# A two-layer graph network on one core: less work on GpSimd, fp16 parts for layer one's sums, another order of the same steps

## The diff under test

- GpSimd no longer makes `away` and `x_minus_1`. ScalarE's look at the adjacency, which was a relu with a running sum, becomes an exponential of -200 times the adjacency, written as bf16 `unmask` (one where the entry is zero); TensorE multiplies it by minus the large diagonal. The minus one of the second elu goes into the bias matmul and into `x2`'s maximum, `max(v, -1) + min(exp(v + 1), 1) + x`, and `q2` reads `x_in`.
- `neg_mean` is gone: GpSimd subtracts the mean itself. `var_eps` is made on GpSimd ahead of the power, in both layer norms.
- Layer one's `h` is scaled by 4096 and split in two fp16 parts. The mask stays fp32r, and `agg1` reads its upper half words as fp16 with a stride of two (1.875 where the mask is one); `w_root1` and `w_rel1` are scaled back once.
- The degrees are also copied to a row of counts, and the final look at the kinds sums zeros and ones in a few small instructions more.
- The four engines' steps and the DMA queue's stand in lists written out, in another order.

```diff
             def rstd2_of(b):
+                pool.wait_ge(s_mv2, b + 1)
+                nc.gpsimd.tensor_scalar(var_eps2[b % 2][:], mean_var2[b % 2][:, :, 1], LN_EPS,
+                                        1.0 / (H_SCALE * H_SCALE), ALU.add, ALU.mult).then_inc(s_vareps2, 1)
+                pool.wait_ge(s_vareps2, b + 1)
+                nc.gpsimd.tensor_tensor(rstd2[b % 2][:], var_eps2[b % 2][:], minus_half[:],
+                                        ALU.pow).then_inc(s_rstd2, 1)
...
-            def away_of(b):
-                    nc.gpsimd.tensor_scalar(away[b % 4][:], mask[b % 4][:].bitcast(F32), 1.0, -1.0,
-                                            ALU.mult, ALU.add).then_inc(s_away4, 1)
...
-            def x_minus_1_of(b):
-                    nc.gpsimd.tensor_scalar(x_minus_1[b % 2][:], x_in[b % 4][:], 1.0, -1.0,
-                                            ALU.mult, ALU.add).then_inc(s_xm1, 1)
...
-                    nc.scalar.activation(above_1[:], adj_in[b % 2][:, tiles, :], ACT.Relu,
-                                         bias=minus_one[:, 0:1],
-                                         accum_out=above_sums[:, 2 * b + half:2 * b + half + 1]
+                nc.scalar.activation(unmask[b % 4][:, tiles, :], adj_in[b % 2][:, tiles, :], ACT.Exp, scale=-200.0,
+                                     accum_out=zeros_ones[:, 2 * b + half:2 * b + half + 1]
...
-            def ln_inputs2_of(b):
-                    nc.vector.tensor_scalar(neg_mean2[b % 2][:], mean_var2[b % 2][:, :, 0], -1.0, None, ALU.mult)
-                    nc.vector.tensor_scalar(var_eps2[b % 2][:], mean_var2[b % 2][:, :, 1], LN_EPS,
-                                            1.0 / (H_SCALE * H_SCALE), ALU.add, ALU.mult).then_inc(s_lnin2, 1)
...
-                    aggregate(gnn_a, (h_hi[b % 2], h_lo[b % 2]), mask[b % 4], s_agg1)
+                aggregate(gnn_a, (h_hi[b % 2], h_lo[b % 2]), mask[b % 4][:].bitcast(F16)[:, :, 1:2 * NODES:2], s_agg1)
...
+                nc.vector.tensor_scalar(zeros_ones[:, ones_of:ones_of + TILES], gnn_a[:, 0:2 * TILES:2], 0.0, None,
+                                        ALU.add)
```

VectorE's list, one step of it before and after (`s` is the step, `b` the batch of `min` after):

```diff
-                mask_of(s - 1); out_of(s - 5, 0); min_of(s - 4, 0); q2_of(s - 3); bias_of(s - 4, 0)
-                x2_of(s - 3); stats2_of(s - 3); mean_var2_of(s - 3); ln_inputs2_of(s - 3); agg1T_of(s - 2)
-                min_of(s - 4, 1); out_of(s - 5, 1); stats1_of(s); bias_of(s - 4, 1); a1T_of(s - 2)
-                y1T_of(s - 2); out_of(s - 5, 2); mean_var1_of(s); h3_lo_of(s - 3); min_of(s - 4, 2)
-                y1_lo_of(s - 2); bias_of(s - 4, 2); min_of(s - 4, 3); bias_of(s - 4, 3); g3T_lo_of(s - 3)
-                h3T_lo_of(s - 3); ln_inputs1_of(s); agg2T_of(s - 2); deg_of(s - 1); out_of(s - 5, 3)
-                inv_deg_of(s - 1); h_lo_of(s - 1)
+            stats1_of(7); min_of(3, 0); bias_of(3, 0); mask_of(6); q2_of(4); x2_of(4); stats2_of(4)
+            mean_var2_of(4); out_of(2, 0); agg1T_of(5); min_of(3, 1); bias_of(3, 1); mean_var1_of(7)
+            out_of(2, 1); min_of(3, 2); a1T_of(5); y1T_of(5); h3_lo_of(4); out_of(2, 2); h_lo_of(6); y1_lo_of(5)
+            bias_of(3, 2); h3T_lo_of(4); g3T_lo_of(4); min_of(3, 3); agg2T_of(5); deg_of(6); out_of(2, 3)
+            inv_deg_of(6); bias_of(3, 3)
```

More of the change, by code:

```diff
@@ L86, in build @@
         z1 = ring("z1", 2, [TILES, DIM])
-        h_hi = ring("h_hi", 2, [TILES, DIM], F32R)
-        h_lo = ring("h_lo", 2, [TILES, DIM], F32R)
+        h_hi = ring("h_hi", 2, [TILES, DIM], F16)
+        h_lo = ring("h_lo", 2, [TILES, DIM], F16)
         deg = ring("deg", 2, [TILES])
@@ L213, in _, with load_x, load_adj @@
         def _(sp):
[L214 to L226, removed]
-            def transpose_of(b, t):
[L229 to L234, removed]
+            def load_x(b):
+                if b >= 4:
+                    sp.wait_ge(s_q2, b - 3)
+                    sp.wait_ge(s_z1, b - 3)
+                sp.dma_start(x_in[b % 4][:], x_tiles[b]).then_inc(s_x[b % 4], 16)
+            def load_adj(b, t):
+                if b >= 2:
+                    sp.wait_ge(s_mask, b - 1)
+                    sp.wait_ge(s_unmask[t // 2], b - 1)
+                sp.dma_start(adj_in[b % 2][:, t, :], adj_tiles[b][:, t, :]).then_inc(s_adj[b % 2], 16)
+            def transpose_of(b, t):
+                sp.wait_ge(s_probhi, tile_no(b, t) + 1)
+                sp.wait_ge(s_problo, tile_no(b, t) + 1)
+                if b >= 1:
+                    sp.wait_ge(s_value, tile_no(b - 1, t) + 1)
+                sp.dma_start_transpose(probT[t][:], prob_parts[t % 2][:]).then_inc(s_probT[t], 16)
             def store(b):
-                if here(b):
-                    sp.wait_ge(s_y, TILES * (b + 1))
-                    sp.dma_start(out_tiles[b], y_out[b % 2][:]).then_inc(s_out[b % 2], 16)
+                sp.wait_ge(s_y, TILES * (b + 1))
+                sp.dma_start(out_tiles[b], y_out[b % 2][:]).then_inc(s_out[b % 2], 16)
             load_x(0)
@@ L246, in _ @@
                 load_adj(1, t)
[L248 to L261, removed]
+            load_x(2); load_adj(2, 0); load_adj(2, 1); load_x(3); load_adj(2, 2); load_adj(2, 3); load_adj(3, 0)
@@ L347, in step @@
[L347 to L360, removed]
+                pool.wait_ge(s_mv1, b + 1)
+                nc.gpsimd.tensor_scalar(var_eps1[b % 2][:], mean_var1[b % 2][:, :, 1], LN_EPS,
+                                        1.0 / (H_SCALE * H_SCALE), ALU.add, ALU.mult).then_inc(s_vareps1, 1)
@@ new lines, in rstd1_of @@
+                pool.wait_ge(s_vareps1, b + 1)
+                nc.gpsimd.tensor_tensor(rstd1[b % 2][:], var_eps1[b % 2][:], minus_half[:],
+                                        ALU.pow).then_inc(s_rstd1, 1)
+            def z1_of(b):
+                if b >= 2:
+                    pool.wait_ge(s_hlo, b - 1)
+                    pool.wait_ge(s_zT, b - 1)
+                pool.wait_ge(s_x[b % 4], arrivals(b, 4))
+                pool.wait_ge(s_rstd1, b + 1)
+                for t in range(TILES):
+                    last = nc.gpsimd.tensor_scalar(z1[b % 2][:, t, :], x_in[b % 4][:, t, :],
+                                                   mean_var1[b % 2][:, t, 0:1], rstd1[b % 2][:, t:t + 1],
+                                                   ALU.subtract, ALU.mult)
+                last.then_inc(s_z1, 1)
@@ new lines, in rstd2_of @@
+            def rstd2_of(b):
+                pool.wait_ge(s_mv2, b + 1)
[4 more added lines that the diff above has]
+                                        ALU.pow).then_inc(s_rstd2, 1)
+            def z2_of(b):
+                if b >= 1:
+                    pool.wait_ge(s_h3lo, b)
+                pool.wait_ge(s_x2, b + 1)
+                pool.wait_ge(s_rstd2, b + 1)
+                for t in range(TILES):
+                    last = nc.gpsimd.tensor_scalar(z2[:, t, :], x2_kept[:, b, t, :],
+                                                   mean_var2[b % 2][:, t, 0:1], rstd2[b % 2][:, t:t + 1],
+                                                   ALU.subtract, ALU.mult)
+                last.then_inc(s_z2, 1)
@@ new lines, in prob_lo_of @@
+            def prob_lo_of(b, t):
+                if t >= 2:
+                    pool.wait_ge(s_probT[t - 2], 16 * (b + 1))
+                elif b >= 1:
+                    pool.wait_ge(s_probT[t + 2], 16 * b)
+                pool.wait_ge(s_probhi, tile_no(b, t) + 1)
+                nc.gpsimd.tensor_tensor(prob_parts[t % 2][:, NODES:2 * NODES], prob[t % 2][:],
+                                        prob_parts[t % 2][:, 0:NODES], ALU.subtract).then_inc(s_problo, 1)
+            rstd1_of(0); z1_of(0); rstd1_of(1); z1_of(1); rstd1_of(2); z1_of(2); rstd2_of(0); z2_of(0)
@@ L513, in _ @@
-            for s in range(BATCHES + 3):
-                step(s)
+                act.wait_ge(s_zT, b + 1)
+                if b >= 1:
+                    act.wait_ge(s_root1, b)
+                nc.scalar.activation(hT[:], gnn_c[:], ACT.Relu).then_inc(s_hT, 1)
+            def h_hi_of(b):
+                act.wait_ge(s_z1, b + 1)
+                if b >= 2:
+                    act.wait_ge(s_agg1, b - 1)
+                nc.scalar.activation(h_hi[b % 2][:], z1[b % 2][:], ACT.Relu).then_inc(s_hhi, 1)
@@ new lines, in unmask_of @@
+            def unmask_of(b, half):
+                tiles = slice(half * TILES // 2, (half + 1) * TILES // 2)
+                act.wait_ge(s_adj[b % 2], TILES * arrivals(b, 2))
+                if b >= 4:
+                    act.wait_ge(s_score, TILES * (b - 3))
+                nc.scalar.activation(unmask[b % 4][:, tiles, :], adj_in[b % 2][:, tiles, :], ACT.Exp, scale=-200.0,
+                                     accum_out=zeros_ones[:, 2 * b + half:2 * b + half + 1]
+                                     ).then_inc(s_unmask[half], 1)
@@ new lines, in t4_of @@
+            def t4_of(b, t):
+                n = tile_no(b, t)
+                act.wait_ge(s_score, n + 1)
+                if n >= 2:
```

(228 more changed lines are left out.)

866 lines of the change are left out of this document (364 added, 502 removed).

## What the kernel has to compute

```python
h = jnp.maximum(_layernorm(x), 0.0)                    # x: (16, 512, 128), adj: (16, 512, 512) int32
mask = (adj == 1).astype(x.dtype)                      # the other mask is (adj == 1) & (adj != 1): empty
deg = jnp.maximum(mask.sum(axis=1), 1.0)[..., None]
def conv(x, w_rel, w_root, b):
    agg = jnp.einsum('bij,bid->bjd', mask, x) / deg
    return x @ w_root + b + agg @ w_rel[1]
h = elu(conv(h, w_rel1, w_root1, b1))
h = elu(conv(h, w_rel2, w_root2, b2))
x = x + h
h = jnp.maximum(_layernorm(x), 0.0)
e_k = leaky_relu(einsum('bid,bjd->bij', h * a_k, h), 0.2)
scores = where(adj == 1, e_0, -9e15)                   # kinds 2, 3, 4 take e_1, e_2, e_3
out = x + einsum('bij,bjd->bid', softmax(scores), h)
```

## Where the time went without the edit

| | before |
|---|---|
| median of 3 runs | 339.04 us |
| the profiled execution's own time | 337.52 us |
| its span | 335.4 us |
| busy PE, DVE, ACT, POOL over the span | 286.5, 281.9, 233.5, 238.1 us |
| busy PE, DVE, ACT, POOL from 150 to 200 us | 46.14, 47.93, 39.45, 41.86 us of 50 |
| granted TensorE clock from 50 to 300 us | 1.00 |
| `neg_mean` and `var_eps` of layer norm one, DVE, x16 each | 2.6 and 2.7 us |
| `neg_mean` and `var_eps` of layer norm two, DVE, x16 each | 15.5 and 2.5 us |
| `away` and `x_minus`, POOL, x16 each | 36.9 and 9.9 us |

### Its profile

How to read it: one execution, slowest core, us unless ns; L and a number is a source line. 1 busy time by engine, 2 the same in 40 slices (tenths; PEclk the granted TensorE clock), 3 DMA queues, 4 the chain that set the end, 5 groups by cost and what they waited for, 6 DMA issues and landing times.

```text
span 335.4 us, 7418 instructions
## 1 busy us (share of the span) xinstructions
PE 286.5 (85%) x2205; PEld 222.1 (66%) x2234; DVE 281.9 (84%) x880; ACT 233.5 (70%) x402; POOL 238.1 (71%) x263
## 2 busy tenths in 40 slices
PE   8668597989898989989898989898998989996563
PEld 8436374868686767768685868676777768675343
DVE  4645678999999999999999999999999988885541
ACT  1623447877786978868687878796887878573750
POOL 3612557787879696978878787969697983838250
PEclk9898989999999999999999999999999999996985
DMA  7914014566574838375666756593746346173454
GB/s 201 323 49 149 0 32 128 125 116 157 109 189 95 207 77 209 84 185 124 166 149 156 156 112 175 103 214 72 174 89 145 92 85 106 37 121 72 88 110 112
DMA packets 95036, 42.71 MB, mean 127 GB/s; under 512 B 69906, under 2 KB 86804, under 8 KB 94996
## 3 DMA queue, kind: packets, MB, share of 16 engines
q1 hardware_dynamic: 93696, 41.96, 54.1%
q10 hardware_dynamic: 1300, 0.27, 0.4%
HBM read 21.24 MB, written 4.19 MB: 76 GB/s over the span
## 4 chain that ended last, share of the span: by engine, by line
PE 46%; DVE 28%; issue 15%; DMA 5%; ACT 3%; POOL 1%; DVEq 1%; SPq 1%; POOLq 0%; ACTq 0%
PE gnn_b L865 10%; PE gnn_c L921 5%; DVE mask L565 5%; DVE stats L682 4%; DVE x_kept L673 3%; PE score_ps L980 3%; PE value_ps L996 3%; PE value_ps L1001 3%; PE value_ps L998 3%; DMA probT<-prob_parts 3%; PE gnn_a L965 3%; DVE agg1T L620 3%; DVE agg2T L657 3%; DVE q L666 3%; PE gnn_b L929 2%
## 5 line engine op out<-in xcount | busy, mean ns | idle before, releaser
L344 POOL TENSOR_TENSOR prob_parts<-prob,prob_parts 128x512 f16<-128x512 f32 x64 | 74.8, 1169 | 32.2 <-ACT prob_parts L489 31.9
L298 POOL TENSOR_SCALAR z<-x_in,neg_mean,rstd 128x128 f32<-128x128 f32 x64 | 53.9, 853 | 0.8 <-POOL rstd L287 0.8
L483 ACT ACTIVATE prob<-score,exp_bias 128x512 f32<-128x512 f32 x64 | 46.3, 723 | 3.2 <-DVE exp_bias L751 2.6
L740 DVE CUSTOM_DVE_ANT_0 score<-score_ps,t 128x512 f32<-128x512 f32 x64 | 43.5, 679 | 4.5 <-ACT t L474 4.3
L489 ACT ACTIVATE prob_parts<-score,exp_bias 128x512 f16<-128x512 f32 x64 | 45.7, 715 | 1.8 <-DMA probT<-prob_parts 1.7
L996 PE MATMUL value_ps<-h_hi,probT 128*128 128x130 f16 x256 | 37.6, 226 | 10.1 <-DMA probT<-prob_parts 6.9
L287 POOL TENSOR_TENSOR rstd<-var_eps,minus_half 128x4 f32<-128x4 f32 x16 | 16.2, 1014 | 40.3 <-DVE var_eps L588 40.3
L474 ACT ACTIVATE t<-score_ps 128x512 f32<-128x512 f32 x64 | 38.1, 596 | 8.7 <-PE score_ps L986 7.3
L980 PE MATMUL score_ps<-h3T_hi,g3T_hi 128*128 128x512 f32 x64 | 37.8, 591 | 1.8 <-DVE h3T_lo L718 1.8
L996 PEld LDWEIGHTS value_ps<-h_hi,probT 128*128 128x128 f16 x256 | 25.5, 100 | 18.3 <-issue 10.0
L409 ACT ACTIVATE above<-adj_in,minus_one 128x1024 bf16<-128x1024 int32 x32 | 36.7, 1146 | 1.4 <-DMA adj_in<-in_adj 1.4
(11 more groups left out here) (97 smaller groups left out, 792.6 us busy)
## 6 DMA issues: line engine op xcount, KB each, us to landing
adj_in<-in_adj SPq DMA_DIRECT2D x64, 256.0 KB, 3.2
x_in<-in_x SPq DMA_DIRECT2D x16, 256.0 KB, 4.4
out<-y_out SPq DMA_DIRECT2D x16, 256.0 KB, 3.3
probT<-prob_parts SPq DMA_TRANSPOSE x64, 3.1
w_root_sb<-in_L_gnn_w_root ACTq DMA_DIRECT2D x2, 64.0 KB, 3.1
w_rel_sb<-in_L_gnn_w_rel ACTq DMA_DIRECT2D x2, 64.0 KB, 4.1
a_cols<-in_L_gnn_a ACTq DMA_DIRECT2D x4, 0.5 KB, 6.5
b_rows<-in_L_gnn_b ACTq DMA_DIRECT2D x2, 0.5 KB
```

Of the source, the lines that this page charges most:

```text
L298: last = nc.gpsimd.tensor_scalar(z1[b % 2][:, t, :], x_in[b % 4][:, t, :], neg_mean1[b % 2][:, t:t + 1], rstd1[b % 2][:, t:t + 1], ALU.add ...
L344: nc.gpsimd.tensor_tensor(prob_parts[t % 2][:, NODES:2 * NODES], prob[t % 2][:], prob_parts[t % 2][:, 0:NODES], ALU.subtract).then_inc(s_p ...
L483: nc.scalar.activation(prob[t % 2][:], score[n % 3][:], ACT.Exp, scale=-1.0, bias=exp_bias[b % 2][:, t:t + 1]).then_inc(s_prob, 1)
L740: nc.vector.tensor_tensor_reduce(out=score[n % 3][:], in0=score_ps[n % 3][:], in1=t4[t % 2][:], scale=-SLOPE, scalar=3e38, op0=ALU.add, op ...
```

## Expected

It took a TensorE-VectorE round trip per batch, 18.11 us, as the bound. VectorE's relief leaves TensorE's 16.7 us as floor, a round 17.3 us; 0.8 us over 15 rounds is 12 us, so 339 - 12 = 327 us, range 316 to 337.

## Timing with the edit

Slower: a run takes 2.1% more time than it did.

The changed kernel takes 347.41 us, the median of 4 runs (343.97 to 351.34), beside 339.26 us before (338.25 to 339.58, 4 runs): 1.021 times the time before, with a 95% interval of 1.011 to 1.031. It is slower; that it is so by a full 2% the interval leaves open. The runs spread over 7 us; the four of before beside them lie within 1.3 us. The profiled execution took 343.97 us with a span of 341.8 us, which is 6.4 us over the span before.

What follows compares the result with a forecast made beforehand.

Steps and rivals of the forecast that it cites:

- GpSimd loses `away` and `x_minus`: GpSimd's list: loses 2.9 us a round, gains two small instructions; it didn't set the round before.
- the old loop: One round trip between TensorE and VectorE per batch, from one start of agg2 to the next, 18.11 us.
- The part on VectorE: VectorE loses both neg_mean and both var_eps, 1.46 us a round, adds a 0.15 us copy; falls to 16.1 us.
- The sum: Whole kernel: TensorE's 16.7 us becomes the floor, a round takes 17.3 us; 339 - 12 gives 327 us.
- The two terms of the sum: Rounds: 0.8 us less over 15 rounds, 12 us; filling and draining: plus or minus little.
- TensorE's idle time: In each round: half of it stays beside TensorE's 16.7 us floor, so a round takes 17.3 us.
- The other way to a slower kernel: VectorE's h_lo ahead of y1_lo: agg2 1.18 us later, rounds 0.4 us longer, 345 us; slower had chance 0.08.
- The ends: Filling and draining: plus or minus little; the final count adds under 1 us.
- The final count: At the kernel's end: adds under 1 us.
- fp16 parts: Layer one's matmuls on TensorE: same 512 columns streamed, so at most 0.2 us a round gained.

## Review

### Why the prediction was wrong

**The main cause.** The prediction was 327 us, faster, and the kernel took 347.41 us, 1.021 times the time before (1.011 to 1.031). What failed is one step: that GpSimd loses `away` and `x_minus`, 2.9 us a round, gains two small instructions, and so does not set the round. The step put the rewritten normalization at nothing. The change wrote it on GpSimd as subtract, multiply instead of add, multiply, and for 128x128 fp32 the first pair takes a median of 795 to 806 ns and the second 450. There are eight such instructions in a batch's round, so GpSimd gained about 8 x 0.35 = 2.8 us a round, which is nearly all that the removal of `away` and `x_minus` had freed. With add put back and nothing else changed, the changed kernel took 326.4 us, 21.0 us less; in a pair on one chip, both with the first mask moved forward, it was 345.8 us with subtract and 326.2 us with add. With subtract put into the kernel before, and nothing else changed, that one went from 339.1 to 361.4 us. Swapping the two operations makes the rows wrong by twice the mean, but the values are not what sets the time: the kernel before computes right rows with add at 450 ns, the changed one wrong rows with add at 448 to 452, and subtract is slow with right rows (795 to 806) and with wrong ones (790 to 794). The operation is the cause, then, and neither the strided mean column nor the order of the lists is.

**Why it reached the end of the kernel.** GpSimd's total busy time hardly changed (238.1 us before, 237.0 after), and at 83% in the middle of the run it doesn't look like a bound. But all eight normalizations stand on a closed loop: the second `z`, then ScalarE's `h3_hi` and exponentials, then GpSimd's low parts, the first `z`, the root, and the second `z` of the next batch. That loop takes 17.96 us in the changed kernel, against the 18.11 us of the TensorE and VectorE loop before. A part of the 17.96 us is blocking: four `z` of layer norm one took 4.41 us from 157.62 us on, where four at the median take 3.2, while VectorE's mask ran from 159.52 to 160.75 us. The prediction named the old loop and asked what would shorten it; it did not add up the new list of GpSimd with what it waits for. With the two small instructions at the 0.2 us that each measured, its terms take GpSimd from 15.2 us a round to 12.7; it was busy for 14.9.

**The part on VectorE was right in direction, and its number by luck.** The prediction took VectorE from 17.4 to 16.1 us a round. In the changed kernel it fell to 42.72 us in 50, or 15.3 us a round. Besides the removed instructions (23.3 us over the run), layer one's `h_lo` fell from 1182 to 680 ns and layer two's from 1243 to 692, which the prediction had not counted. Each has two inputs in SBUF. Layer two's now begins when GpSimd is idle, because it waits for ScalarE's `h3_hi`, which follows the end of the second `z`; layer one's begins at 153.03 us, just ahead of a GpSimd instruction at 153.23, and it is that one which is long now (1.50 us). This goes with the Trainium skill, SBUF — State Buffer, section Who interferes with whom: a VectorE instruction with two SBUF inputs contends with a GpSimd instruction that reads SBUF, one in a 2-port mode with any, and the engine that issues later blocks. The trace of the kernel before agrees in one more place, where a `neg_mean` of four elements took 1.04 us and ended 0.02 us after a GpSimd instruction; that it ran in a 2-port mode no row shows. With add put back `h_lo` is as short (684 and 690 ns), but `q` went from 689 to 1420 ns beside GpSimd, and VectorE is at 47.41 us in 50, or the forecast 16.1 us a round: two changes of blocking that nobody forecast nearly cancel.

**The sum fits the kernel without the slow operation, in part by luck.** The prediction said that TensorE would become the bound, with a round of 17.3 us and 327 us in all. With add put back TensorE was busy for 49.7 of 50 us, the round was 16.98 us and the time 326.4 us, so the mechanism was right there. The two terms of the sum were not: of the 1.13 us that the round lost, 0.8 had been forecast, since TensorE's idle time was not half kept but nearly gone; from the first `agg2T` to the last the profile is 14.8 us shorter, not 12. At the ends it lost 3.4 us, where next to nothing had been forecast. That the two misses cancel is luck.

**The other way to a slower kernel was the wrong one.** The prediction feared that `h_lo`, now ahead of `y1_lo`, would make `agg2` late and lengthen the round by 0.4 us. With add put back the order is the same and the round is 16.98 us, so that order costs nothing of this size.

**The ends were mis-sized.** They were put at little more than zero, and under 1 us for the final count. In the profile the first `agg2T` came 3.5 us later and the stretch after the last one was 2.4 us longer. The first mask stands behind the statistics of batch one, whose x landed at 11.5 us, and starts at 12.60 us, where it started at 9.25 before; the reciprocal degrees come 2.8 us later (14.86 against 12.04). The other 0.65 us are lost after them: the two matmuls of `w_root1`, 1.92 us from 16.00, now stand ahead of the first sum over neighbours, and stood behind it before; and the granted clock from 16 to 19 us was 0.50, where it was 0.85. No run separates these two. With the mask moved ahead of the statistics it started at 8.70 us, but the reciprocal degrees and the first `agg2T` came only 1.6 us earlier, since they waited for other things, and the time, 345.8 us, could not be told from 347.4. In the draining, the last `z` took 3.1 us where it took 1.7. The final count was sized right: from the last reciprocal on, its six small VectorE instructions included, it is 1.9 us where it was 1.1 with two small ones.

**fp16 parts.** The matmuls of layer one's sums went from 403 to 392 ns in the record for the low part, from 429 to 404 ns for the high part, and their weight loads from 197 to 98 ns. At four matmuls of each a round that is about 0.14 us of TensorE's record, within the 0.2 us that the prediction allowed; it was not run by itself.

**What stays open.** The profile of the changed kernel is 6.4 us longer than before, the medians differ by 8.2 us. Its four runs spread over 7 us; with add put back the spread is 0.7 us. The spread of the kernel before depends on the occasion: 1.3 us beside the changed kernel, 6.9 us beside the experiments. With the first mask moved forward, still with subtract, one round of 20.9 us was seen to start from an adjacency tile that landed 1.13 us late for the mask, after which VectorE and GpSimd blocked each other and GpSimd stood idle for 2.83 us. That this also makes the long runs of the changed kernel itself is likely, and not shown: its one profile, of the shortest of its four runs, has no such round. A kernel that keeps the change but makes the negated mean and adds it, with right rows, was not run.

### What to carry to other kernels

When an instruction on GpSimd is rewritten to save one elsewhere, price the new form from a row of exactly that pair of operations; "the same shape, the same number of operations" is not a price. Check a relieved engine by adding up its new list around the loop that it closes with the others, since an engine at 83% busy can set the round. A negated mean made on VectorE for 0.16 us when unblocked can be cheaper than a subtraction made four times on GpSimd at 0.35 us more each.

### What the runs showed of the hardware that was not expected

A GpSimd tensor_scalar of 128x128 fp32 with two per-partition columns takes a median of 448 to 452 ns as add, multiply and of 790 to 806 ns as subtract, multiply, in both kernels and whether the first column is packed or strided. The prediction had taken the two to cost the same. The Trainium skill, GPSIMD Engine Reference, section Elementwise — side-by-side cycle accounting, prices the loop body by the number of operations per element; both pairs have two, and here they differ by a factor of about 1.8, so the measurement decides.

An instruction on four elements a partition can be long for another engine's sake: VectorE's `neg_mean` took 970 ns on average beside GpSimd, while the same instruction in layer norm one, where GpSimd was idle, took 163 ns.
